# SyncE issues the third z load and the first chunk of x without waiting for the parameters

**Profile.** How to read it: one execution, slowest core, us unless ns; L and a number is a source line. 1 busy time by engine, 2 the same in 40 slices (tenths; PEclk the granted TensorE clock), 3 DMA queues, 4 the chain that set the end, 5 groups by cost and what they waited for, 6 DMA issues and landing times.

```text
span 2869.0 us, 137851 instructions
## 1 busy us (share of the span) xinstructions
PE 2738.8 (95%) x62010; PEld 1859.0 (65%) x62010; DVE 2172.9 (76%) x3085; ACT 1823.1 (64%) x2424; POOL 1732.6 (60%) x624
## 2 busy tenths in 40 slices
PE   6877849999999999999999999999999999999998
PEld 4555536666666666666666666666666666666666
DVE  7999977777777777777777777777777777777775
ACT  4666646666666666666666666666666666666664
POOL 4777767666555666665556666655566666555650
PEclk9998979999999999999999999999999999999999
DMA  8988900111111111111111111111111111111111
GB/s 356 411 330 328 367 23 25 47 47 47 47 47 47 32 40 47 47 47 47 47 47 33 39 47 47 47 47 47 47 33 39 47 47 47 47 47 47 31 30 36
DMA packets 146942, 235.36 MB, mean 82 GB/s; under 512 B 4342, under 2 KB 135544, under 8 KB 135688
## 3 DMA queue, kind: packets, MB, share of 16 engines
q1 hardware_dynamic: 145216, 226.51, 22.6%
q0 software_dynamic: 192, 0.59, 0.1%
q10 hardware_dynamic: 1032, 0.21, 0.0%
HBM read 176.96 MB, written 50.33 MB: 79 GB/s over the span
## 4 chain that ended last, share of the span: by engine, by line
PE 84%; DVE 8%; issue 5%; POOL 2%; ACT 0%; ACTq 0%; DVEq 0%; DMA 0%; POOLq 0%
PE pair L1053 52%; PE pair L1101 10%; PE pair L1085 9%; DVE reg_o L832 4%; PE pair L1116 4%; PE pair L1118 3%; PE pair L1117 3%; PE pair L1071 3%; DVE reg_a L849 1%; DVE reg_g L797 1%; POOL ln_rstd L505 0%; POOL reg_z L495 0%; POOL reg_z L449 0%; POOL reg_x L510 0%; POOL reg_g L324 0%
## 5 line engine op out<-in xcount | busy, mean ns | idle before, releaser
L1053 PE MATMUL pair<-wth,reg_v 128*32 128x384 f16 x24576 | 1590.9, 327 | 1.2 <-ACT reg_g L643 1.0
L1053 PE MATMUL pair<-reg_w,reg_v 128*32 128x384 f16 x12288 | 1036.1, 326 | 0.3 <-issue 0.2
L923 DVE TENSOR_TENSOR reg_g<-pair,reg_g 128x768 f16<-128x768 f32 x512 | 490.2, 957 | 592.9 <-ACT reg_g L664 592.3
L1053 PEld LDWEIGHTS pair<-wth,reg_v 128*32 128x32 f16 x24576 | 655.4, 97 | 331.6 <-ACT reg_g L643 1.8
L643 ACT ACTIVATE reg_g<-pair,wback 128x768 f32<-128x768 f32 x512 | 460.8, 900 | 514.6 <-PE pair L1101 514.5
L918 DVE SCALAR_TENSOR_TENSOR pair<-pair,reg_g 128x768 f32<-128x768 f32 x512 | 492.1, 961 | 58.3 <-PE pair L1053 53.5
L912 DVE TENSOR_TENSOR reg_v<-pair,reg_v 128x1024 f16<-128x1024 f32 (+1 forms) x512 | 466.3, 952 | 3.3 <-ACT reg_v L652 3.3
L664 ACT ACTIVATE reg_g<-pair 128x768 f16<-128x768 f32 x512 | 412.7, 806 | 39.5 <-DVE pair L918 22.8
L1053 PEld LDWEIGHTS pair<-reg_w,reg_v 128*32 128x32 f16 x12288 | 329.7, 97 | 146.9 <-issue 3.0
L669 ACT ACTIVATE reg_a<-pair 128x768 f16<-128x768 f16 x256 | 207.7, 811 | 321.4 <-PE pair L1071 321.4
L510 POOL TENSOR_TENSOR reg_x<-reg_z,reg_x 128x1512 f16<-128x1512 f32 x64 | 197.2, 3082 | 345.4 <-ACT reg_x L622 345.4
(11 more groups left out here) (138 smaller groups left out, 3835.6 us busy)
## 6 DMA issues: line engine op xcount, KB each, us to landing
reg_v<-in_x SPq DMA_DIRECT2D x12, 4096.0 KB, 13.4
out<-reg_o SPq DMA_DIRECT2D x64, 768.0 KB, 4.6
reg_x<-in_L_conv_z SPq DMA_DIRECT2D x36, 1024.0 KB, 11.8
reg_z<-in_L_conv_z SPq DMA_DIRECT2D x36, 1024.0 KB, 12.3
reg_x<-in_x SPq DMA_DIRECT2D x32, 768.0 KB, 6.6
reg_z<-in_x SPq DMA_DIRECT2D x32, 768.0 KB, 6.6
mk<-in_L_conv_mask POOLq DMA_DIRECT2D x3, 192.0 KB, 2.8
reg_w<-in_L_conv_w_v ACTq DMA_DIRECT2D x1, 64.0 KB
```

The lines of the kernel that those rows point to most:

```text
L923: dve.tensor_tensor(gt[:, c % 4, 1, :, :], ps_o[c % 2], gt[:, c % 4, 0, :, :], op=ALU.subtract).then_inc(glo_sb, 1)
L1053: last = mm(ps_o[c % 2][32 * j:32 * j + 32, a, :], v[:, b, T * s + k, h * HC:(h + 1) * HC], w[:, k, h, :], start=k == 0 and n == 0, stop=k ...
```

**Old kernel.**

| what | value |
|---|---|
| time, median of 3 runs | 2872.18 us (2868.95 to 2872.62) |
| the profiled execution: its time / its span | 2870.89 us / 2869.0 us |
| PE, DVE, ACT, POOL busy, share of the span | 95%, 76%, 64%, 60% |
| stretch 0 to 10 us: DMA share, GB/s | 0.71, 230 |
| stretch 10 to 25 us: DVE busy, DMA share, GB/s | 5.74 of 15, 0.94, 384 |
| stretch 25 to 60 us: PE busy, DVE busy, GB/s | 33.36 of 35, 35.00 of 35, 358 |
| stretch 60 to 100 us: PE busy, DVE busy, GB/s | 31.92 of 40, 40.00 of 40, 414 |
| z load, issue to landing, shortest / median / longest | 4.8 / 12.1 / 21.3 us |
| x chunk, issue to landing, shortest / median / longest | 12.1 / 13.4 / 16.3 us |

**Task.**

```python
zn = layer_norm(z, gamma_z, beta_z)
logits = jnp.einsum('bqkz,zh->bhqk', zn, w_z) + b_z[None, :, None, None]
logits = logits + (INF * (mask - 1.0))[:, None, :, :]
w = jax.nn.softmax(logits, axis=-1)
mn = layer_norm(m, gamma_m, beta_m)          # m is the group norm of x, 32 groups
v = (mn @ w_v + b_v).reshape(B, S, N, H, C)
o = jnp.einsum('bhqk,bskhc->bsqhc', w, v)
g = jax.nn.sigmoid(mn @ w_g + b_g).reshape(B, S, N, H, C)
out = x + (o * g).reshape(B, S, N, H * C) @ w_o + b_o
```

**Change tried.** The wait for the parameters ahead of z tile 2 is taken out. SyncE then issues all six first z loads and the first chunk of x one behind the other. Everything else stays as it is, VectorE's own wait for the parameters too.

```diff
             for n in range(ITER):
-                if n == 2:
-                    sp.wait_ge(par_load, 12 * 16)
                 if n == BEFORE_X:
                     load_chunk(0)
                 load_z(n * ZB, n)
```

**Outcome.** Run time went up by 0.72%.

With the wait taken out the kernel takes 2892.73 us (2889.28 to 2893.19, median of 3 runs) against 2872.18 us before: 20.6 us more, a ratio of 1.0072 with a 95% interval of 1.0054 to 1.009. It is slower, by 0.7%, and the interval is clear of 1.

The account below looks back on a forecast made before the run. The prediction took VectorE, held at the start by the last parameter load and then without slack, to bound the first stage. It added a 17 us later landing to 2872.2 us: 2889 us, range 2877 to 2896.

Parts of the forecast that it names:

- No wait ends earlier on the path: First 40 us: by 25.06 us every buffer VectorE then needs has landed, so earlier z and x gain nothing.
- The parameters get one packet through per packet of z: DMA queues, both at work: parameter queue gets about one small packet per 8 KB z packet, 47 against 41 in 1 us.
- How long the parameters take: Start of kernel: 834 parameter packets at 47 per us take 18 us, not one; last parameter 15 to 20 us later, taken 17.
- a ratio somewhat above one to one: DMA queues: parameters pass somewhat more than one packet per z or x packet, speeding them against x's slowing; no size given.
- this backlog: Queue q1 after the change: about 8.4 MB more of z and x stand there, some 22 us at 384 GB/s.
- The shift reaches the end in full: First stage, VectorE without slack (40.0 us busy of 40): everything behind the parameters moves along, 17 us on the total.
- strongest rival: DMA queues: small packets slip through in bursts, landing by 12 to 14 us; about 2875 us, no change; chance of same 0.11.

**Why the prediction was right in direction and range, and short in one term.**

The main cause is shown: the z and x loads that no longer wait share the DMA engines with the twelve small parameter loads, both queues are served packet for packet, and everything that computes waits for the last parameter. It landed at 30.6 us instead of 10.6, and the kernel became 20.6 us slower (2892.73 us against 2872.18).

- **No wait ends earlier on the path: right.** When the z statistics started at 25.06 us, the buffers then needed were full, and the others (x among them) landed before VectorE came to them. With every z load held back until all parameters had landed, VectorE still ran without a gap and started 2.7 us earlier (7.87 us against 10.56), and the kernel took 2869.36 us against 2871.89, with an interval that reaches no change.
- **The parameters get one packet through per packet of z: right.** The forecast read it from 47 packets against 41 in one us of the kernel before. In the kernel after it was 48 against 49 from 9 to 10 us, 64 against 64 in the 5 us of x, and 686 against 686 from 8 to 28 us. With x in 2 KB packets in place of 32 KB ones, same bytes, same place in the queue, the parameters landed at 18.3 us and not at 30.6, and the kernel took 2879.34 us. If the bytes beside the parameters alone decided, it would have stayed at about 2892 us.
- **How long the parameters take: the term that was mis-sized.** In the kernel before, 834 parameter packets passed in one us once z had run out. The forecast put them at 47 per us, which is 18 us, and took a shift of 17, between 15 and 20; it measured 20.05. The rate of 47 per us held only beside z, whose packets are 8 KB. Beside x, with 32 KB in each, it was 13 per us (64 in 5 us). The forecast set that off against a ratio somewhat above one to one, and there was none. A count of packets gives the size: at 8 us of the kernel after, 719 packets of z and x were still to come, and 846 of the parameters. At one to one the parameters cannot end before z and x do, so the term is the drain time of the added loads: their 8.4 MB take 20.3 us at the 414 GB/s measured from 10 to 25 us. The forecast had this backlog, as 22 us at 384 GB/s, and did not use it for the shift.
- **The shift reaches the end in full: right.** The forecast let everything behind the parameters move along with them. In five kernels the start of VectorE and the time moved together. Against the kernel before (start at 10.56 us) they moved by -2.7 and -2.5 us with all z behind the parameters, +5.1 and +4.8 us with two more z tiles ahead of them, +7.7 and +7.5 us with all loads early and x in pieces, +20.05 and +20.6 us with the change. Pieces with the wait kept moved the start by +0.2 us and the time by -0.9 us, which its interval can't tell from nothing. VectorE is busy for all of 60 to 100 us, and the first load of the second stage went out 20.09 us later.
- **The forecast's strongest rival did not occur.** It had the small packets slip through in bursts while the other queue was deep, and land by 12 to 14 us with no change in time. They did not. They did so only when it had run out: 551 in one us with two more z tiles ahead, right after 49 in one us.

**What to carry to other kernels.**

Small loads that start the computation should have the DMA engines to themselves. Count the packets of each queue that has work at the same time, and not only the bytes: at one to one, n small packets take the time of n packets of the other queue. Here that was 49 small packets per us beside rows of 8 KB, 145 beside rows of 2 KB and 13 beside rows of 32 KB. A wait that holds large loads back, as here, works as a priority for the small ones and cost nothing that could be measured. Before it is taken out, look at whether anything waits for the loads that it holds.

**What the runs showed that was not expected.**

- A packet of the x chunk is its full row of a partition: 2.10 MB in 64 packets is 32 KB each. The DMA engines moved 420 GB/s with them (2.10 MB in 5 us), and still the other queue got only 13 packets per us.
- SyncE's 16 issues of 256 KB each took 14.19 us when all loads were early, and 8.22 us in the kernel that waits for the parameters first. No run here isolates why.
- With nothing beside them (all z and x issued behind them), the last of the twelve parameter loads landed 1.3 us after its issue (6.53 to 7.87 us); in the kernel before, with two z tiles beside them, 3.8 us after (6.77 to 10.56 us).
